# First mixture of experts: from every expert for every token to sorted tiles of one expert each

### What does this kernel compute?

```python
def reference(x, ctx, ...):                       # x: 8 x 256 x 128, float32
    x = x + _L0_xattn_ref(_layernorm(x), ctx, ctx, ...)   # attention with relative scores, 16 heads
    x = x + _L0_ffn_ref(_layernorm(x), Wr, W1, W2, W3)    # the first mixture of experts
    x = x + _L1_xattn_ref(_layernorm(x), ctx, ctx, ...)   # attention, 16 heads
    x = x + _L1_ffn_ref(_layernorm(x), ...)               # the second mixture, 16 experts
    return x

def _L0_ffn_ref(x, Wr, W1, W2, W3):               # DIM 128, 8 experts, HIDDEN 192
    xf = x.reshape(-1, C)                         # 2048 tokens
    w, idx = jax.lax.top_k(xf @ Wr, 2)
    w = jax.nn.softmax(w, axis=-1)
    comb = jnp.sum(w[:, :, None] * jax.nn.one_hot(idx, 8), axis=1)
    h = jnp.einsum('nc,ech->neh', xf, W1)
    g = jnp.einsum('nc,ech->neh', xf, W3)
    y = jnp.einsum('neh,ehc->nec', jax.nn.silu(h) * g, W2)
    return jnp.einsum('nec,ne->nc', y, comb)
```

### Which lines change?

The mixture computes for each token its two chosen experts alone. The tokens are taken in two halves of 1024. For each half the kernel ranks the chosen tokens by expert (a product with a triangular matrix) and gives every (token, expert) pair a place in a list of 23 tiles of 128 slots, in which a tile holds one expert's tokens. Sixteen indirect DMAs from GpSimd scatter the normalized tokens to those slots in DRAM. The slots are filled once, early in the first attention, with rows of x, so that those nobody takes hold numbers. A loop of 24 steps then loads two tiles at a time, transposes them, multiplies them with the gate and up weights of the tile's expert (the number of the expert is loaded into a register of TensorE and addresses the weights), and stores the results of the down product to DRAM. Indirect DMAs gather the two results of each token, and VectorE adds them to X with their weights. The ranking of the first half and its scatter lie within the first attention, those of the second half in the loop; the results of the last four batches are gathered and added in the second attention. The weights' split into high and low parts moves from the mixture into the first attention.

```diff
...
@@ -227,13 +229,14 @@
             sp.dma_start(X_tiles[:, IT:], x_tiles[:, IT:]).then_inc(x_in[1], 16)
             mask_rows(1, range(G // 2))
             scores_ahead(0, 0)
+            next(ahead["sync"])
             for b in range(B - 1):
                 p = b % 2
                 if b + 2 < B:
                     sp.wait_ge(ring_read, FILLS * b + VALUES + 1)
                     sp.dma_start(ctxT[:, p, :], d["ctxT"][:, bass.ds((b + 2) * S, S)]).then_inc(ctx_in[p], 16)
                 scores_ahead(b + 1, 1 - p)
-                if b == B - 3:
+                if b == 1:
                     next(ahead["sync"])
 
         @block.gpsimd
@@ -273,10 +276,14 @@
                         rowmax[:, g % 2, t, :].unsqueeze(2).to_broadcast([P, HH, P * (t + 1)]),
                         ALU.subtract).then_inc(tm_ready, 1)
 
+            SHARED = {(1, 0): 1, (1, 2): 1, (2, 3): 1, (3, 0): 2, (5, 0): 1,
+                      (7, 0): 1, (7, 1): 1, (7, 2): 1, (7, 3): 1}
             inverse_deviation(0, 0)
             for p in range(2):
                 nc.gpsimd.memset(kmask[:, p].bitcast(F32), 0.0).then_inc(kmask_zero, 1)
             inverse_deviation(1, 1)
+            next(ahead["gpsimd"])
             add_bias(0)
             add_bias(1)
             for b in range(B):
@@ -286,7 +293,7 @@
                         add_bias(b + 2)
                     if g == 1 and b + 2 < B:
                         inverse_deviation(b + 2, b % 2)
-                    if g == 1 and b >= B - 2:
+                    for _ in range(SHARED.get((b, g), 0)):
                         next(ahead["gpsimd"])
 
         @block.vector
@@ -378,6 +385,17 @@
                 stack(0, 0, c)
             statistics(1, 1)
             normalize(1, 1)
+            SHARED = {(3, 0): 1, (3, 1): 1, (4, 0): 1, (4, 2): 1, (5, 0): 1, (5, 1): 1, (6, 0): 1, (6, 2): 1,
+                      (7, 0): 1, (7, 1): 2, (7, 2): 1, (7, 3): 1}
+            FINAL = {(3, 0): 2, (5, 0): 4, (7, 1): 6}
+            def routing(b, g):
+                if (b, g) in FINAL:
+                    dve.wait_ge(x_new, FINAL[b, g])
+                for _ in range(SHARED.get((b, g), 0)):
+                    next(ahead["vector"])
             for b in range(B):
                 p = b % 2
                 begun, more, further = b >= 1, b + 1 < B, b + 2 < B
...
@@ -418,6 +433,7 @@
             act.dma_start(bkR[:], d["bkR0"]).then_inc(extras, 16)
             act.dma_start(bkL[:], d["bkL0"]).then_inc(extras, 16)
             act.wait_ge(weights, 16 * 5)
+            ahead["fill_slots"](act)
 
             def read(b, fill):
                 return act.wait_ge(ring_full, FILLS * b + fill + 1)
...
+def routed_experts(nc, ctx, X, ident, bank, x_dram, d, ahead, ahead_at):
+    E, HID, HALF = 8, 192, 96
+    T = 4
+    PIECES, PARTS = 4, 2
+    PART = PIECES // PARTS * T
+    TILES = (2 * P * PART + (P - 1) * E) // P
+    STEPS = [(h, j, min(2, TILES - j)) for h in range(PARTS) for j in range(0, TILES, 2)]
+    N = len(STEPS)
+    first = [sum(n for _, _, n in STEPS[:s]) for s in range(N + 1)]
+    PAD = 6
+    LOADS = 2
...
+    slots = [nc.dram_tensor(f"m0_slots{h}", [TILES * P, D], F32).ap() for h in range(PARTS)]
+    slots_out = [nc.dram_tensor(f"m0_slots_out{h}", [TILES * P, D], F32).ap() for h in range(PARTS)]
...
+    w_high, w_low = sem("w_high"), sem("w_low")
...
+    def gather(pool, b):
+        h = b // 4
+        if b % 4 == 0:
+            for r in range(2):
+                steps = [s for s in range(N) if STEPS[s][0] <= h and s % 2 == r]
+                pool.wait_ge(y_out[r], 16 * len(steps))
+        after(pool, x_new, b - 1)
+        for t in range(IT):
+            k = IT * (b % 4) + t
+            for j in range(2):
+                nc.gpsimd.indirect_dma_start(
+                    fetched(b)[:, t, j, :], None, slots_out[h],
+                    bass.IndirectOffsetOnAxis(index[h][:, j, k:k + 1].bitcast(U32), 0)).then_inc(y_in[b % 2], 16)
+    def combine(dve, b):
+        h = b // 4
+        dve.wait_ge(y_in[b % 2], 16 * 2 * IT * (b // 2 + 1))
+        for j in range(2):
+            for t in range(IT):
+                k = IT * (b % 4) + t
+                ins = nc.vector.scalar_tensor_tensor(tokens(X, b, t), fetched(b)[:, t, j, :], weight[h][:, j, k:k + 1],
+                                                     tokens(X, b, t), ALU.mult, ALU.add)
+            if j == 0:
+                ins.then_inc(added, 1)
+                dve.wait_ge(added, b + 1)
+        ins.then_inc(x_new, 1)
...
+        def load(s):
+            h, j, n = STEPS[s]
+            if j == 0:
+                sp.wait_ge(scattered, 16 * 2 * PART * (h + 1))
+            after(sp, turned_full, s - LOADS + 1)
+            sp.dma_start(xt[:, s % LOADS, 0:n, :],
+                         slots[h][P * j:P * (j + n), :].rearrange("(n p) d -> p n d", p=P)).then_inc(x_in[s % LOADS], 16)
+        def store(s):
+            h, j, n = STEPS[s]
+            sp.wait_ge(ys_ready, s + 1)
+            sp.dma_start(slots_out[h][P * j:P * (j + n), :].rearrange("(n p) d -> p n d", p=P),
+                         ys[:, s % 2, 0:n, :]).then_inc(y_out[s % 2], 16)
+        load(0)
+        load(1)
+        for s in range(N):
+            if s >= 3:
+                store(s - 3)
+            if s + 2 < N:
+                load(s + 2)
+            if s in ahead_at["sync"]:
+                next(ahead["sync"])
+        for s in range(N - 3, N):
+            store(s)
+    def fill_slots(act):
+        for h in range(PARTS):
+            for r in range(0, TILES * P, B * S):
+                n = min(B * S, TILES * P - r)
+                act.dma_start(slots[h][r:r + n, :].rearrange("(p r) d -> p (r d)", p=P),
+                              x_dram[0:n, :].rearrange("(p r) d -> p (r d)", p=P)).then_inc(slots_filled, 16)
+    FILLED = 16 * PARTS * len(range(0, TILES * P, B * S))
...
+        def weight_low(e):
+            pool.wait_ge(w_high, e + 1)
+            nc.gpsimd.tensor_tensor(Wl[:, e, :], raw[:, e % RAW, :], Wh[:, e, :].bitcast(F32), ALU.subtract
+                                    ).then_inc(w_low, 1)
+        def scatter(h, ks):
+            if h:
+                pool.wait_ge(scattered, 16 * 2 * PART * h)
+            else:
+                pool.wait_ge(slots_filled, FILLED)
+            pool.wait_ge(index_ready, h + 1)
+            for k in ks:
+                for j in range(2):
+                    nc.gpsimd.indirect_dma_start(
+                        slots[h], bass.IndirectOffsetOnAxis(index[h][:, j, k:k + 1].bitcast(U32), 0),
+                        xn[:, PART * h + k, :], None).then_inc(scattered, 16)
+        yield
+        for e in range(0, E, 2):
+            weight_low(e)
+            weight_low(e + 1)
+            yield
+        inverse_deviation(0)
+        yield
+        inverse_deviation(1)
+        yield
+        scatter(0, range(0, 2))
+        yield
+        inverse_deviation(2)
+        for k in range(2, PART, 2):
+            scatter(0, range(k, k + 2))
+            yield
+        inverse_deviation(3)
+        scatter(1, range(PART))
+        gather(pool, 0)
+        gather(pool, 1)
+        next(ahead["gpsimd"])
+        next(ahead["gpsimd"])
+        next(ahead["gpsimd"])
+        gather(pool, 2)
+        gather(pool, 3)
...
+        def places(h):
+            dve.wait_ge(route_read, rank_fill(h) + 1)
+            def over(x, n):
+                return x.unsqueeze(1).to_broadcast([P, n, E])
+            square = grid[:, 0:E, :]
+            link(dve, nc.vector.tensor_tensor(square, rank[:, PART, :].unsqueeze(2).to_broadcast([P, E, E]),
+                                              over(sizes, E), ALU.is_gt))
+            link(dve, nc.vector.tensor_reduce(count[:], square, AX.X, ALU.add))
+            link(dve, nc.vector.tensor_tensor(square, over(count[:], E), earlier, ALU.mult))
+            link(dve, nc.vector.tensor_reduce(begin[:], square, AX.X, ALU.add))
+            link(dve, nc.vector.tensor_scalar(base[:], begin[:], float(P), 1.0, ALU.mult, ALU.add))
+            link(dve, nc.vector.tensor_tensor(place[:], rank[:, 0:PART, :], over(base[:], PART), ALU.add))
+            link(dve, nc.vector.tensor_tensor(place[:], place[:], chosen[:, 0:PART, :], ALU.mult))
+            nc.vector.tensor_reduce(last[:], place[:], AX.X, ALU.max)
+            link(dve, nc.vector.tensor_reduce(total[:], place[:], AX.X, ALU.add))
+            nc.vector.tensor_scalar(index[h][:, 1, :], last[:], -1.0, None, ALU.add)
+            link(dve, nc.vector.tensor_tensor(total[:], total[:], last[:], ALU.subtract))
+            nc.vector.tensor_scalar(index[h][:, 0, :], total[:], -1.0, None, ALU.add).then_inc(index_ready, 1)
...
+        def owners(h):
+            link(dve, nc.vector.tensor_tensor(count[:], count[:], begin[:], ALU.add))
+            link(dve, nc.vector.tensor_tensor(grid[:, 0:TILES, :], count[:].unsqueeze(1).to_broadcast([P, TILES, E]),
```

(221 more changed lines are left out.)

272 lines of the change are left out of this document (269 added, 3 removed).

### Where does the old version spend its time?

How to read it: one execution, slowest core, us unless ns; L and a number is a source line. 1 busy time by engine, 2 the same in 40 slices (tenths; PEclk the granted TensorE clock), 3 DMA queues, 4 the chain that set the end, 5 groups by cost and what they waited for, 6 DMA issues and landing times. The chain is left out here.

```text
span 677.4 us, 11653 instructions
## 1 busy us (share of the span) xinstructions
PE 597.3 (88%) x3488; PEld 392.8 (58%) x3488; DVE 489.7 (72%) x1473; ACT 391.7 (58%) x788; POOL 260.2 (38%) x221
## 2 busy tenths in 40 slices
PE   2788798888888788999999979999999997999997
PEld 1356566656656554555555646666666654667764
DVE  5376666776786768687876767788778864788764
ACT  1667576776766443334334557778877763554552
POOL 6144454644656465232333430100012040554543
PEclk9789899999999979999999999999999998999999
DMA  9899989889899030000000101111041100000000
GB/s 268 233 338 309 307 258 297 274 270 299 279 330 295 27 106 1 0 1 0 1 1 0 23 17 40 40 41 31 11 118 32 33 1 8 29 0 17 17 6 25
DMA packets 89788, 74.25 MB, mean 110 GB/s; under 512 B 5456, under 2 KB 86224, under 8 KB 89728
## 3 DMA queue, kind: packets, MB, share of 16 engines
q1 hardware_dynamic: 88576, 72.91, 35.8%
q0 software_dynamic: 144, 0.52, 0.2%
q10 hardware_dynamic: 1008, 0.08, 0.1%
HBM read 34.70 MB, written 30.41 MB: 96 GB/s over the span
## 5 line engine op out<-in xcount | busy, mean ns | idle before, releaser
L271 POOL TENSOR_TENSOR a_Tm<-a_T,a_rowmax 128x512 f32<-128x512 f32 x64 | 94.3, 1473 | 95.1 <-DVE a_rowmax L342 94.8
L1822 PE MATMUL bank<-m_s_xparts,m_s_parts 128*128 128x512 f32 x360 | 123.9, 470 | 1.3 <-PEq L1307 0.9
L916 DVE TENSOR_REDUCE a_nmax<-bank 128x2 f32<-128x512 f32 x128 | 87.5, 696 | 16.6 <-PE bank L1141 15.3
L1038 ACT ACTIVATE a_PT<-bank 128x512 f32<-128x512 f32 x128 | 73.5, 611 | 35.8 <-PE bank L1158 35.5
L1721 ACT ACTIVATE m_s_tanh<-bank 128x512 f32<-128x512 f32 x84 | 50.3, 598 | 73.1 <-PE bank L1822 71.7
L1631 DVE SCALAR_TENSOR_TENSOR m_s_gated<-m_s_tanh,bank 128x512 f32<-128x512 f32 x84 | 57.4, 683 | 45.0 <-ACT m_s_tanh L1721 44.9
L1822 PEld LDWEIGHTS bank<-m_s_xparts,m_s_parts 128*128 128x128 f32 x360 | 68.1, 195 | 37.4 <-issue 26.0
L1857 PE MATMUL bank<-m_s_hid,m_s_Wd 128*128 128x512 f32 x168 | 88.0, 609 | 0.2 <-POOL m_s_hid L1504 0.2
L342 DVE CUSTOM_DVE_ANT_0 a_T<-bank,a_tr 128x128 f32<-128x128 f32 (+1 forms) x256 | 75.5, 352 | 11.3 <-PE bank L591 9.5
L462 ACT COPY a_qe<-bank 128x512 f32<-128x512 f32 x96 | 55.1, 595 | 36.5 <-PE bank L580 29.3
L1495 POOL TENSOR_TENSOR m_s_xsparts<-m_s_xs,m_s_xsparts 128x512 fp32r<-128x512 f32 x32 | 41.0, 1282 | 75.4 <-ACT m_s_xsparts L1740 75.4
(11 more groups left out here) (158 smaller groups left out, 1120.4 us busy)
## 6 DMA issues: line engine op xcount, KB each, us to landing
relative_scores<-a_qe SPq DMA_DIRECT2D x32, 512.0 KB, 5.1
a_tr<-relative_scores SPq DMA_DIRECT2D x32, 512.0 KB, 5.8
relative_scores<-a_qe SPq DMA_DIRECT2D x32, 256.0 KB, 4.8
a_tr<-relative_scores SPq DMA_DIRECT2D x32, 256.0 KB, 4.0
a_kmask<-a_kst SPq DMA_DIRECT2D x64, 128.0 KB, 3.8
relative_scores<-a_mask SPq DMA_DIRECT2D x8, 512.0 KB, 6.6
a_ctxT<-in_ctxT_dram SPq DMA_DIRECT2D x16, 128.0 KB, 4.0
out_dram<-X SPq DMA_DIRECT2D x4, 256.0 KB, 2.3
```

The lines of the kernel that those rows point to most:

```text
L271: nc.gpsimd.tensor_tensor(Tm[:, g % 2, :, c], T[:, g % 2, :, c], rowmax[:, g % 2, t, :].unsqueeze(2).to_broadcast([P, HH, P * (t + 1)]), A ...
L916: nc.vector.tensor_reduce(nmax[:, g % 2, f // 2, c:c + QUAD + 1:QUAD], score_bank(u, f)[:].rearrange("p (h j) -> p h j", j=S), AX.X, ALU.m ...
L1038: nc.scalar.activation(PT[:, g % 2, f].rearrange("p j i -> p (j i)"), stb[f % 2][:], ACT.Exp, scale=SCALE).then_inc(pt_ready, 1)
L1822: ins = nc.tensor.matmul(to, parts[:, which, wp, i, :], x[:, xp, :], start=(n == 0), stop=(n == 2))
```

### How fast was the old version?

| | |
|---|---|
| time, median of 3 runs | 679.96 us (678.94 to 681.67) |
| the profiled execution: time, span | 679.29 us, 677.4 us |
| mean granted clock of TensorE | 0.972 of full speed |
| TensorE matmuls busy | 597.3 us, 88% of the span, 3488 matmuls |
| VectorE busy | 489.7 us, 72% |
| ScalarE busy | 391.7 us, 58% |
| GpSimd busy | 260.2 us, 38% |
| moved by DMA | 74.25 MB, mean 110 GB/s |

### What did the forecast say?

TensorE bounds the old mixture; the new loop was to be bound by its load and store chain, about 120 us where 155 went. With 13, about 4 and 3 us added elsewhere: 680 - 35 + 20 = 665 us, between 630 and 702.

### Faster or slower?

New time over old: 1.0793, so slower.

The changed kernel takes 735.63 us (732.01 to 744.47) where the kernel before took 680.67 in the same comparison: 1.0793 times as long, 95% interval 1.0738 to 1.0847. It is slower by 55 us.

A forecast was written before the change was run, and what follows sets the result against it.

The forecast's parts named there:

- the attention would absorb most of the routing: First attention: the added routing and slot filling were charged 13 us in all.
- GpSimd's indirect transfers: Last batch of the first attention: 16 indirect transfers on GpSimd, counted within the 13 us charged to that stage.
- DMA bytes bind the attention: First attention: DMA engines 0.94 busy, so 3 MB more for filling slots costs about 10 us at 286 GB/s.
- a step waits for a load issued behind a store: New loop: load(s+2) stands behind store(s-3), a chain of 5.6 us for 19 steps, about 120 us in all.
- the rival: New loop: register loads stall TensorE, its clock drops, a step takes 8 us, the kernel 705; slower had chance 0.32.
- register loads would cost over 1 us each: New loop, strongest way to be slower: register loads over 1 us each stall TensorE; kernel 705 us.
- The small terms: About 4 us for scatter and first load, and 3 us for combining in the second attention.

### Why was the prediction wrong?

The measured outcome is 735.63 us against 680.67, slower by 55 us, where 665 was forecast. Its main cause: work for the mixture was put into the first attention, and that attention became 46 to 49 us longer (last update of X at 281.4 and 284.4 us in two kernels with the same attention, 235.3 before), while the new loop of 24 steps, which was to pay for it, took 156 to 159 us in two kernels with the same loop, and 163 in the changed kernel's own profile, where the old mixture took 155. Taking the routing's pieces out of the attention brought its end back to 239.8 us; issuing each load ahead of the earlier step's store, and nothing else, brought the mixture down to 105 us and the kernel to 684.29 us, 0.7% over the kernel before.

**That the attention would absorb most of the routing: this step failed, and it made the kernel slower than before.** The forecast charged 13 us: 10 for 3 MB more of DMA, because the DMA engines were 0.94 busy, which left 3 for some 70 small VectorE operations and 16 indirect transfers, with no working for that 3. It cost 46 to 49, so the miss is 33 us or more; that of the loop, below, is about as large (158 less 120). The four computing engines were 51 to 86% busy in the attention before. Their idle share is no room where it is each engine's wait for another in a ring that the batch goes round: a piece of 3 us in VectorE's queue came ahead of the keys, TensorE waited 1.99 us, ScalarE 2.89, and over the stage TensorE's waits for these keys went from 5.3 to 17.4 us and the DMA share fell to 0.82. Four batches of 24.9 to 26.7 us went to 28.4 to 30.2, and the last two from 17.1 and 11.2 to 28.5 and 21.2. With the pieces behind the attention, all batches but the first were back at about what they had taken before the change, the keys' waits at 5.4 us and the DMA share at 0.94.

**Within it, GpSimd's indirect transfers were mis-sized.** Each holds GpSimd 0.96 us and 0.30 more before the next, so 16 take 20 us, within the last two batches, which took 17 and 11 us before and in which GpSimd also feeds TensorE. With plain stores in their place the attention ended 12 to 15 us earlier; the other 30 or so of the 41.6 us are by difference, the rest of the pieces, and were not taken apart further.

**A small operation can be long.** The copy of 128x8 elements in the choice of experts took 1.68 us at 156.90, beside a GpSimd subtraction that ran from 156.66 for 1.89 us; with the routing alone, behind the attention, the same copy took 0.17. The Trainium skill, page "SBUF — State Buffer", section "Who interferes with whom", says that VectorE in its two-port mode and GpSimd hold a shared port by turns, and that whichever issues second is blocked until the first ends. By that rule, the trace agrees: the copy ended just after the subtraction, 0.03 us by the rows; which mode the copy ran in, no row shows.

**That DMA bytes bind the attention: too large.** The forecast's 10 us for the fill were 4 (the kernel before with the fill alone: ratio 1.0052, interval 1.0025 to 1.0079). A DMA share of 0.94 was not a proof that bytes set the pace.

**That a step waits for a load issued behind a store: right in kind, too small in size.** The forecast had 5.6 us a step and 120 for the loop; it was 6.7 to 6.8 in the settled steps of two kernels with the same loop and 156 to 159 in all, and 7.05 and 163 in the changed kernel's own profile, with 8.5 us a step where the second half is routed (301.30 to 335.33 us, four steps) and 14.8 from the last step's transposes to the scores. That profile shows one step, from load to load:

```profile
375.69 0.47 SPq L913 DMA_DIRECT2D m_s_xt<-m_slots  x1
378.07 0.69 PE L1272 MATMUL bank<-identity,m_s_xt 128*128 128x128 f32 x2 [1.30 <-DMA m_s_xt<-m_slots]
379.46 0.63 PE L1306 MATMUL bank<-identity,m_s_hid 128*96 128x128 f32 x2 [0.70 <-issue]
379.89 1.92 PE L1319 MATMUL bank<-m_s_Wd,m_s_hidT 96*128 x8
381.84 0.37 ACT L1194 COPY m_s_ys<-bank 128x256 f32<-128x256 f32 x1 [1.34 <-PE bank L1319]
382.24 0.36 SPq L919 DMA_DIRECT2D m_slots_out<-m_s_ys  x1
382.64 0.64 SPq L913 DMA_DIRECT2D m_s_xt<-m_slots  x1
```

From start to start: 2.38 us for the load, 1.39 for two transposes and the register loads behind them (0.8 forecast), 0.43 and 1.95 for the transposes of hidden and the down products (1.1 forecast), 0.40 for the copy out and 0.40 for the store (0.6 each forecast); the sum is 6.95. The load, the copy and the store were right or high. TensorE's part was low: 3.8 us where 1.9 were forecast. The page "DMA: Bandwidth & Descriptors" of the Trainium skill, section "Rules for kernel authors", asks to issue a DMA early and wait late; by that rule the trace agrees, as the mixture went from 156 us or more to 105 when only the order of load and store was turned.

**The clock was left to the rival, and it fell.** In the wait TensorE is idle, and its granted clock was 0.66 in the loop, a mix of its levels of 1.2 and 2.4 GHz: the eight matmul records of a step's down products took 1.92 us there and 1.06 at 366.57, in a step that ran at 2.4 GHz (granted clock 1.00 from 365 to 371 us):

```profile
366.57 1.06 PE L1319 MATMUL bank<-m_s_Wd,m_s_hidT 96*128 x8
```

That step took 5.3 us (365.37 to 370.66), 1.7 less than the one above, with one register load fewer. With products added into the wait the clock was 0.89 and the step 6.4 us, 0.3 to 0.4 less than in two kernels with the same loop at 0.67, though the added products also stood in the way; but the later steps of that kernel, without added products, were shorter by as much. So the clock has a part in the step, but its size is not shown.

**That register loads would cost over 1 us each: no.** Rows of TensorE's queue in the changed kernel:

```profile
L1282 PEldq TENSOR_LOAD <-m_s_owner x46: 295/300/495, 285.3 to 443.9; - x46
L1282 PEldq FUSED_REGOPS  x46: 151/151/165, 285.9 to 444.3; - x46
```

**The small terms held.** From the attention's end to the first product took 5.4 us more than before (4 forecast), and everything behind the first scores 3.2 more (3 forecast), with its gathers and combinations.

Either miss alone would have turned the forecast: with the loop at its forecast length the kernel would still be slower, by estimate 735.6 - (158 - 120) = 698 us, and with the attention at its forecast price 735.6 - (46 - 13) = 703.

### What carries over to other kernels?

Idle time of an engine in a stage whose engines hand each batch round is not free: look whether the stage's next batch stands behind the inserted piece in the same queue, and charge the piece in full if it does: here the routing cost 42 us inside the attention, and putting it behind the attention instead, where it hides nothing, made the kernel only 13 us slower (748.24 after 735.63). In a loop with loads and stores on one queue, ask of each load which earlier instruction in that queue it stands behind, and what that one waits for; two lines exchanged were worth some 50 us here. Counting a large saving of matmul work is the easy half: it is worth what the new loop's chain leaves of it.

### What did the runs show of the hardware that was not expected?

An indirect DMA of 128 rows held GpSimd for 0.96 us and the next one began 1.27 us after the first had begun, within the attention and behind it. A copy of 8 elements a partition took 1.68 us twice beside a GpSimd subtraction in the attention, and 0.17 us all four times when the routing ran behind the attention. Two plain stores of 512 KB each from SBUF to DRAM held up the first load, which waited for them, by 8 us from their issue. An ordinary load of 128 KB took 2.3.
